# One part of the feed-forward weights rebuilt as threshold sums in cross-attention instead of by VectorE in self-attention

**Profile.** How to read it: one execution, slowest core, us unless ns; L and a number is a source line. 1 busy time by engine, 2 the same in 40 slices (tenths; PEclk the granted TensorE clock), 3 DMA queues, 4 the chain that set the end, 5 groups by cost and what they waited for, 6 DMA issues and landing times. The chain is left out here.

```text
span 479.1 us, 6538 instructions; the slowest of 8 cores (470.5 to 479.1 us)
## 1 busy us (share of the span) xinstructions
PE 392.8 (82%) x1904; PEld 239.3 (50%) x1904; DVE 368.2 (77%) x517; ACT 140.9 (29%) x219; POOL 67.1 (14%) x74
## 2 busy tenths in 40 slices
PE   0878986399889998898898646999999969858985
PEld 0323465377655865486547413433333313428974
DVE  2278689959997898879899877878797863768841
ACT  0210120011211121111213124527657646813650
POOL 1002005005300421042114320000001000100430
PEclk9997999789979999999997786599999979986988
DMA  7579694731204200120426444720000000000001
GB/s 198 196 232 275 210 339 155 215 118 68 111 0 149 89 1 1 60 88 1 123 67 87 47 103 143 181 114 0 24 2 23 2 22 1 23 1 1 2 0 44
DMA packets 14404, 42.14 MB, mean 88 GB/s; under 512 B 4968, under 2 KB 5680, under 8 KB 11684
## 3 DMA queue, kind: packets, MB, share of 16 engines
q1 hardware_dynamic: 13940, 41.38, 28.8%
q10 hardware_dynamic: 432, 0.36, 0.3%
HBM read 34.95 MB, written 2.55 MB: 78 GB/s over the span
## 5 line engine op out<-in xcount | busy, mean ns | idle before, releaser
L1717 PE MATMUL x_ps<-x_passed,x_step_ident 128*128 128x512 bf16 (+1 forms) x198 | 60.7, 380 | 7.5 <-DVE x_passed L1520 6.0
L923 PE MATMUL a_pj<-a_xT,ae_chunks 128*128 128x256 f32 x256 | 64.5, 412 | 2.0 <-DMA ae_chunks<-in_wqk 2.0
L923 PEld LDWEIGHTS a_pj<-a_xT,ae_chunks 128*128 128x128 f32 x256 | 52.3, 209 | 10.6 <-issue 2.6
L1585 DVE TENSOR_REDUCE x_mx<-x_pm 128x2 f32<-128x1024 f32 x28 | 34.3, 1224 | 10.8 <-PE x_pm L1670 10.6
L1520 DVE TENSOR_SCALAR x_passed<-w_raw 128x1408 bf16<-128x1408 bf16 x66 | 30.9, 519 | 14.9 <-PE x_ps L1717 14.8
L1717 PEld LDWEIGHTS x_ps<-x_passed,x_step_ident 128*128 128x128 bf16 x198 | 18.4, 99 | 42.2 <-issue 31.4
L877 PE MATMUL a_pj<-ae_chunks,a_xT 128*128 128x512 f32 x64 | 33.6, 682 | 6.3 <-DMA ae_chunks<-in_wg 4.5
L1437 ACT ACTIVATE x_E<-x_pd 128x1024 f32<-128x1024 f32 x28 | 28.5, 1018 | 25.0 <-PE x_pd L1690 24.8
L1447 ACT ACTIVATE x_signs<-w_raw,x_middles 128x1408 bf16<-128x1408 bf16 x24 | 34.4, 1460 | 1.8 <-DVE w_raw L138 0.9
L166 DVE TENSOR_TENSOR a_pos<-a_pos,a_lev 128x1408 bf16<-128x1408 bf16 x30 | 29.5, 985 | 0.0
L877 PE MATMUL a_pj<-ae_wv,a_xT 128*128 128x512 f32 x64 | 29.2, 602 | 0.0
(11 more groups left out here) (215 smaller groups left out, 697.3 us busy)
## 6 DMA issues: line engine op xcount, KB each, us to landing
ae_chunks<-in_wqk SPq DMA_DIRECT2D x8, 1024.0 KB, 10.8
ae_chunks<-in_wg SPq DMA_DIRECT2D x4, 1024.0 KB, 9.8
ae_wv<-in_wv SPq DMA_DIRECT2D x4, 1024.0 KB, 9.6
a_wo<-in_wo SPq DMA_DIRECT2D x4, 1024.0 KB, 6.9
a_lev<-in_w SPq DMA_DIRECT2D x3, 704.0 KB, 6.2
a_aw<-in_w SPq DMA_DIRECT2D x3, 704.0 KB, 6.2
a_wt<-in_w SPq DMA_DIRECT2D x5, 352.0 KB, 3.3
weights_scratch<-a_wt SPq DMA_DIRECT2D x5, 352.0 KB, 2.3
```

The source lines that it names most:

```text
L923: last = mm(pj[:, j % 2, b * T:(b + 1) * T], w[:, c, j * P:(j + 1) * P], xT[:, c, :], start=c == 0, stop=c == C - 1)
L1585: V.reduce_max(mx[:, u % 2, at:at + 9:8], score_banks(u, p)[:], AX_X).then_inc(pm_done, 1)
L1717: step = mm(level_sum[:, c0:c1], step_ident[:, j], ring[:, n % (SIGN_SLOTS if signed else STEP_SLOTS), c0:c1], start=j == 0, stop=j == STE ...
```

**Old kernel.**

| | before |
|---|---|
| time, median of 3 runs | 481.69 us (480.33 to 482.87) |
| time of the profiled execution | 480.67 us |
| its span on the slowest core | 479.1 us (the cores: 470.5 to 479.1) |
| TensorE busy | 392.8 us (82%), 1904 matmuls |
| VectorE busy | 368.2 us (77%), 517 instructions |
| ScalarE busy | 140.9 us (29%) |
| GpSimd busy | 67.1 us (14%) |
| comparison with a threshold, VectorE, in cross-attention | 66 of 519 ns |
| sign, ScalarE, in cross-attention | 24 of 1460 ns |
| threshold sums, TensorE | 198 of 380 ns and 72 of 374 ns |

**Computes.**

```python
x = x + attention(layernorm(x), Wq, Wk, Wv, Wg, Wo, Ws1, Ws2, bs2, g)   # self-attention, 16 heads of 128
x = x + cross(layernorm(x), ctx, mask, mask, Wq, bq, Wk, bk, Wv, bv)    # cross-attention, 16 heads of 16
w1, w2, w3 = nf4_roundtrip(weight1), nf4_roundtrip(weight2), nf4_roundtrip(weight3)   # 1408 x 512 each
y = layernorm(x)
x = x + (silu(y @ w1.T) * (y @ w2.T)) @ w3.T

def nf4_roundtrip(w):            # blocks of 64 values
    q_scalers, qf, mean, packed = nf4_quantize(w)        # index of the nearest of 16 levels of w / max|block|
    return NF4[index] * rebuilt_scaler_of_block
```

**Patch.** The number of parts that self-attention rebuilds becomes 4 instead of 5, so part 4 is the first of seven, no longer six, that cross-attention rebuilds. All counts and orders that depend on `ATT_PARTS` follow from it. Two waits on the loads of the parts that belong to the second weight are only issued where there are such parts.

```diff
-ATT_PARTS = 5
+ATT_PARTS = 4
 CHUNK_SLOTS = 4
@@ cross_attention, sync
                 spread(u)
                 if u + 2 < QUADS:
                     rows(u + 2)
-            sp.wait_ge(done_in, 16 * (ATT_PARTS - PARTS))
+            after(sp, done_in, 16 * (ATT_PARTS - PARTS))
@@ cross_attention, tensor
             def turn_w2(g):
                 if g == 0:
-                    pe.wait_ge(done_in, 16 * (ATT_PARTS - PARTS))
+                    after(pe, done_in, 16 * (ATT_PARTS - PARTS))
                     pe.wait_ge(part_joined, len(SUM_BANKS) * (2 * PARTS - ATT_PARTS))
```

**Effect.** New time over old: 1.018, so slower.

The changed kernel takes 490.07 us (median of 4 runs, 487.99 to 491.95) against 481.02 us for the kernel before: a ratio of 1.018, 95% interval 1.013 to 1.023. It is 9 us slower. All comparisons here leave out executions in which the cores of one half of the chip were granted a lower clock and took longer, which leaves two of four runs of the first experiment.

What follows compares the result with a forecast made beforehand. TensorE was taken to end self-attention's last steps and to pace cross-attention. From 481.7 us, minus 1 for self-attention and plus 10 for cross-attention, it gave 490.5 us and predicted 490 us, range 485 to 494 us.

Steps and rivals of the forecast that it cites:

- the credit of 1 us: Self-attention: the time the stage was predicted to get back from the removed VectorE work, 1 us, at most 3.
- the waits of 1 us: Cross-attention's tail: waits added by VectorE's work on the new part and the slots, perhaps 1 us.
- 481.7 - 1 + 10: Whole kernel: starting time, less self-attention's saving, plus cross-attention's growth, feed-forward unchanged; written as 490.5 us.
- Taking 31 operations from VectorE: Self-attention's last unit: about 27 us of VectorE work removed, mostly hidden because TensorE ends the steps; 1 us back.
- the 12 operations behind the gating: End of self-attention: 12 VectorE rebuilding operations ahead of the last addition, claimed hidden entirely behind TensorE's 8.55 us output projection.
- The new part costs its matmuls: Cross-attention: 45 more TensorE matmuls, 8.9 us; with waits the stage grows by about 10 us.
- It lands behind the last scores, in the tail: Cross-attention's end: the new part's 45 matmuls, 8.9 us, fall after the last scores.
- TensorE sets the pace: Cross-attention: TensorE is the pacing engine, busy 19.94 of 20 us at full clock against VectorE's 17.16.
- VectorE's share of a part: Cross-attention's tail: 11 comparisons, one scaling and three joins, about 9.3 us, claimed only to add to waits of perhaps 1 us.
- On the other side: Self-attention's last unit: VectorE's order paces it; some 12 of 27 us off the path, about 480 us; no separate chance given.

Runs made afterwards that it cites:

- the first experiment: Against the kernel before, self-attention rebuilds four parts and cross-attention still six (part 4 loaded, never rebuilt): 478.5 and 479.3 us.

**Why the prediction was right.**

The main cause of the slowdown is that cross-attention is paced by TensorE, and the change gives it 45 more matmuls. The stage grew from 141.6 to 151.1 us (medians of the cores), and on one core at that median (core 7) TensorE's busy time grew by 9.44 us and the stage by 9.4, while TensorE's idle time stayed at 18 us. What the change takes from VectorE in self-attention was off the path there. The prediction said 490 us, and 490.07 us was measured. That it fits to 0.1 us is luck: single runs of the changed kernel go from 487.99 to 491.95 us, the sum started from 481.7 us where the measured median is 481.0, and the credit of 1 us and the waits of 1 us were each too large. As written, 481.7 - 1 + 10 is 490.7 and not 490.5, which changes nothing.

- *Taking 31 operations from VectorE gives self-attention back 1 us, at most 3, because TensorE's output projection and the context projections end the steps of the last unit.* The mechanism held, and the size was smaller still: the end of the stage did not move (278.5 us before, 278.8 us after, mean of eight cores). From the second output addition of the last unit but one to the end of the stage, mean of eight cores, 34.8 us became 34.4 us, so at most 0.4 us came back of some 22 us of VectorE busy time (226.6 to 204.0 us on core 7; the prediction had put it at 27 us). In place of the 12 operations behind the gating stands a wait of 7.7 us for the projection. With the part taken out of self-attention and not added to cross-attention the same distance was 34.8 us again, self-attention ended at 279.3 us and cross-attention took 141.5 us.
- *The new part costs its matmuls: 30 of 0.213 us and 15 of 0.165 us, 8.9 us, and about 1 us of waits, 10 us in all.* Measured: 9.5 us more by the stage's medians; on core 7 9.4 us of TensorE's busy time and hardly more idle time, so the waits were too large a term. With the part added to cross-attention and still rebuilt in self-attention the kernel took 490.6 us, and cross-attention 151.2 us. The distances agree with the Trainium skill, "TensorE: Matmul & The Clock Gate", section "Wait — 56ns, not 53.3ns?": from start to start a matmul takes its columns divided by 2.4 GHz plus about 2.5 ns, measured there as 215.7 ns at 512 columns. The traces agree, with 0.21 to 0.22 us between starts at 512 columns and 0.16 at 384.
- *It lands behind the last scores, in the tail.* It did: up to the second addition of the attention's result to the running sum `x1` the stage runs as before (133.9 and 133.7 us on core 7), and behind it 7.6 us became 17.3.
- *TensorE sets the pace; VectorE's share of a part, about 9.3 us, only adds to the waits.* The two shares were too near each other to be told apart by the sum, and only the experiments did it. With the comparisons at half width VectorE lost 11.5 us of work and cross-attention only 0.4 us (151.1 to 150.7). With 90 of the 315 threshold sums narrowed from 512 to 64 columns instead cross-attention lost 6.2 us (151.1 to 144.9) and the kernel took 482.4 us. Most of that (5.0 us) came ahead of the tail. In the tail itself, where the new part lands, narrowed sums took 1.1 us off the length for 1.4 us less TensorE work, and narrowed comparisons 0.1 us for 2.6 us less VectorE work. VectorE's share of a part itself measured 8.1 us (107.0 to 115.1).
- *On the other side, VectorE might have paced the last unit, some 12 us off the path, about 480 us.* It didn't. The removal alone took 478.5 and 479.3 us in two runs, at the lower end of the 478.6 to 484.2 us of the kernel before beside it, and its trace shows the saving as waits for TensorE. The changed kernel is only 0.5 us faster than the one that adds the part without removing it. Some credit for the removal, up to the 2 us between these two runs and the median of 481.1, is not ruled out by the times; the traces show none in the length of the stage.

What stays open is how the effects share the shortfall with the narrowed sums, 6.2 us where 10 had been expected. TensorE's work did not fall by less: its busy time fell by 12.0 us (132.77 to 120.77 on core 7). But its idle time grew by 6.0 us (18.1 to 24.1), and its waits for ScalarE behind the stage's start from 2.9 to 8.4 us, so with less TensorE work another engine of the fixed order began to hold it up. The clock is the second effect. Time at the lower level is twice one minus the granted clock, times the stage: about 27 us of 150.9 in the changed kernel at 0.91, about 35 us of 144.9 with narrowed sums at 0.88. At half speed that is at most some 4 us, an estimate. No run held the clock or ScalarE's work still, so the split is not shown.

**What to carry to other kernels.**

Before work is moved from one stage to another, ask in each stage which engine the last step waits for, not which engine has the higher busy share: VectorE was busy for 82% of self-attention (226.6 of 276.6 us), TensorE for 81%, and yet taking a tenth of VectorE's work from its end moved the end by less than 1 us. Work that is split between engines costs the stage the share of the engine that paces it, and two shares of about the same length were told apart here only by shrinking one of them at a time. What such a run gives back can fall short of the work taken away, because the next engine begins to hold up the first: here 12.0 us less TensorE busy time gave 6.2 us, and its waits for ScalarE grew by 5.5.

**What the runs showed of the hardware.**

- With the sums narrowed TensorE spent more time at its lower level, 1.2 GHz. Core 7 shows it. In both kernels its granted clock (`PEclk`) fell once in the second half of cross-attention ahead of the tail, after idle time. In the changed kernel TensorE was busy for 1.92 of 5.80 us, its last wait there 2.92 us for a comparison of VectorE, and the clock was 0.50 in the next 3.3 us. With the narrowed sums it was busy for 2.32 of 4.00 us, and it waited 2.12 us for an exponent of ScalarE; the clock was 0.50 for 6.6 us, and it was 0.50 again at the start of the tail (406.4 to 409.4 us), where a sum of 512 columns was followed by the next sum after 0.43 us (408.05 and 408.48 us). At the higher level, 2.4 GHz, that distance is 0.22 us. Whether the narrow sums or the waits cost the clock is not shown. The changed kernel, core 7, windows and the wait:

```profile
core 7: us, PE busy (x) PEld busy (x) DVE busy (x) ACT busy (x) POOL busy (x), PEclk, DMA share, GB/s
381.40:387.20 5.80, 1.92 (x12) 0.48 (x12) 5.42 (x5) 4.88 (x5) 0.00 (x0) 1.00 0.01 1
387.40:390.70 3.30, 3.13 (x12) 0.62 (x12) 3.07 (x8) 0.45 (x1) 0.00 (x0) 0.50 0.01 2
```

```profile
387.57 0.59 PE L1717 MATMUL x_ps<-x_passed,x_step_ident 128*128 128x512 bf16 x1 [2.92 <-DVE x_passed L1520]
```

the kernel with narrowed sums, core 7, windows and the wait:

```profile
371.50:375.50 4.00, 2.32 (x16) 0.67 (x13) 3.87 (x5) 4.00 (x4) 0.00 (x0) 0.99 0.01 2
375.60:382.20 6.60, 4.50 (x15) 1.08 (x16) 5.52 (x11) 3.21 (x4) 0.00 (x0) 0.50 0.00 1
406.40:409.40 3.00, 3.00 (x10) 1.30 (x11) 2.59 (x5) 0.00 (x0) 0.00 (x0) 0.50 0.00 0
```

```profile
376.08 0.80 PE L1690 MATMUL x_pd<-x_Q,c_K 54*128 54x512 f32 x2 [2.12 <-ACT x_E L1437]
```

and two neighbours in its timeline, in the tail:

```profile
408.05 0.63 PE L1719 MATMUL x_ps<-x_signs,x_step_ident 128*128 128x512 bf16 x1
408.48 0.68 PE L1719 MATMUL x_ps<-x_passed,x_step_ident 128*128 128x64 bf16 x2
```

- Halving a comparison's width does not halve it: 1408 columns of bf16 took 519 ns and 704 took 335 ns, so 0.18 us was saved on each, 12 us on 66 of them. Its share of time that does not shrink with the width is thus about 0.15 us, an estimate from these two durations.
